# Queries loaded by step, with more places for keys, normalised input and sums, in a two-pass causal attention

**Profiler page.** One profiled execution on the slowest core, in us unless ns is written; L12 is line 12 of the kernel. 1 busy time (PEld: TensorE's weight loads), 2 busy tenths in 40 slices (PEclk: granted clock), 3 DMA queues, 4 the chain that ended last, 5 costly groups with the idle time before them and its releaser, 6 DMA issues.

```text
span 1057.5 us, 17589 instructions
## 1 busy us (share of the span) xinstructions
PE 995.1 (94%) x6792; PEld 492.2 (47%) x6792; DVE 739.3 (70%) x893; ACT 651.8 (62%) x1303; POOL 321.7 (30%) x348
## 2 busy tenths in 40 slices
PE   8879799999999989999999899998999998999988
PEld 7635455444544434534444445444454443444434
DVE  6685867677678886778870367666768888778801
ACT  3324456646567745667777456663667774677785
POOL 6485851147380000183001258135010000110000
PEclk9866969999999979999999899988899997999999
DMA  5756070003610042100004314400700000000000
GB/s 159 139 145 74 31 111 11 13 20 83 99 36 17 1 59 32 42 22 30 2 4 54 47 42 87 65 3 30 111 22 1 2 1 1 12 11 2 1 1 20
DMA packets 35666, 43.46 MB, mean 41 GB/s; under 512 B 9344, under 2 KB 21248, under 8 KB 35584
## 3 DMA queue, kind: packets, MB, share of 16 engines
q1 hardware_dynamic: 35584, 42.35, 21.2%
HBM read 27.13 MB, written 14.68 MB: 40 GB/s over the span
## 4 chain that ended last, share of the span: by engine, by line
PE 80%; ACT 7%; DVE 7%; issue 3%; DMA 1%; POOL 1%; SPq 0%; ACTq 0%; POOLq 0%
PE psO L1333 27%; PE psA L1272 18%; PE psS L1319 17%; ACT prob_sb L956 5%; PE psS L1246 4%; DVE pmax L1085 3%; PE psS L1304 3%; PE psS L1306 2%; DVE pmax L1083 2%; PE psA L1277 2%; DMA q_st<-parts_scratch 1%; PE psS L1253 1%; PE psA L1287 1%; PE psO L1376 1%; ACT oraw_sb L965 1%
## 5 line engine op out<-in xcount | busy, mean ns | idle before, releaser
L956 ACT ACTIVATE prob_sb<-psS 128x512 f32<-128x512 f32 (+2 forms) x1108 | 561.7, 588 | 268.0 <-PE psS L1319 264.9
L1085 DVE TENSOR_REDUCE pmax<-psA 128x2 f32<-128x1024 f32 x384 | 458.6, 1220 | 117.7 <-PE psA L1272 116.6
L1319 PE MATMUL psS<-q_st,k_st 50*128 50x512 f32 (+3 forms) x1232 | 406.7, 440 | 8.4 <-ACT prob_sb L956 7.2
L1272 PE MATMUL psA<-k_st,q_st 48*128 48x512 f32 (+3 forms) x1280 | 371.4, 443 | 32.0 <-DVE pmax L1085 15.0
L1333 PE MATMUL psO<-prob_sb,v_sb 128*32 128x512 f32 (+3 forms) x2560 | 315.0, 566 | 12.5 <-ACT prob_sb L956 8.2
L1272 PEld LDWEIGHTS psA<-k_st,q_st 48*128 48x128 f32 x1280 | 180.7, 200 | 265.3 <-DVE pmax L1085 107.5
L1083 DVE TENSOR_REDUCE pmax<-psA 128x4 f32<-128x512 f32 (+2 forms) x192 | 198.9, 1043 | 97.1 <-PE psA L1277 95.6
L842 POOL TENSOR_SCALAR_AFFINE_SELECT prob_sb<-prob_sb 128x512 f32<-128x512 f32 x128 | 81.1, 636 | 562.9 <-ACT prob_sb L956 562.6
L1319 PEld LDWEIGHTS psS<-q_st,k_st 50*128 50x128 f32 x1232 | 200.2, 196 | 111.6 <-ACT prob_sb L956 101.1
L1333 PEld LDWEIGHTS psO<-prob_sb,v_sb 128*32 128x32 f32 x2560 | 51.6, 110 | 100.4 <-issue 43.1
L1277 PE MATMUL psA<-mask_r,mask_l 64*128 64x64 bf16 (+1 forms) x768 | 83.0, 217 | 0.0
(11 more groups left out here) (104 smaller groups left out, 582.9 us busy)
## 6 DMA issues: line engine op xcount, KB each, us to landing
q_st<-parts_scratch SPq DMA_DIRECT2D x42, 256.0 KB, 12.0
parts_scratch<-parts SPq DMA_DIRECT2D x64, 128.0 KB
k_st<-parts_scratch SPq DMA_DIRECT2D x48, 128.0 KB, 4.6
q_st<-spartT SPq DMA_DIRECT2D x256, 2.0 KB
x_sb<-in_L_attn_x SPq DMA_DIRECT2D x7, 512.0 KB, 4.2
out<-x_sb SPq DMA_DIRECT2D x14, 256.0 KB, 2.2
parts_scratch<-parts SPq DMA_DIRECT2D x32, 64.0 KB
oraw_sb<-in_L_attn_x SPq DMA_DIRECT2D x1, 2048.0 KB, 14.7
```

The lines of the kernel that those rows point to most:

```text
L956: nc.scalar.activation(prob[:, g % DEEP, r0:r0 + hp, s0:CH], bank_at(bank)[:, 0:hp * w].rearrange("p (h s) -> p h s", h=hp), ACT.Exp).then ...
L1085: nc.vector.reduce_max(pmax[:, heads[0]:heads[0] + 3:2, i, q], psA[:, two:two + 2, :], AX.X).then_inc(S["a_free"], 1)
L1272: last = mm(bank[:, k * w:(k + 1) * w], q_st[lo:lo + ROWS, n % (2 * KV), heads[o * per + k] % 2, i * P:(i + 1) * P], k_st[lo:lo + ROWS, sl ...
L1319: last = mm(bank[:, h * w:(h + 1) * w], k_st[lo:lo + FULL, key_slot(n, tile), kv, tile % CT * P:(tile % CT + 1) * P], q_st[lo:lo + FULL, n ...
```

**Timings so far.**

- median of 3 runs: 1062.55 us (1062.13 to 1066.18)
- profiled execution: 1059.53 us, span 1057.5 us
- TensorE busy: 995.1 us (94%)
- VectorE busy: 739.3 us (70%)
- ScalarE busy: 651.8 us (62%)
- GpSimd busy: 321.7 us (30%)
- mean granted TensorE clock: 0.932

**Reference program.**

```python
xn = layernorm(x)
q = rope((xn @ wq).reshape(2, 2048, 16, 16)); k = rope((xn @ wk).reshape(2, 2048, 4, 16))
v = (xn @ wv).reshape(2, 2048, 4, 16)                      # head h uses key head h % 4
scores = einsum('bshd,bthd->bhst', q, k) / 4
attn = softmax(where(tril, scores, -inf))
o = einsum('bhst,bthd->bshd', attn, v).reshape(2, 2048, 256) @ wo
f = real(ifft(einsum('bnd,do->bno', fft(xn), w))) + bias
out = x + o + f
```

**Modification.** Queries are loaded for each step (64 KB for each of six transfers) rather than for each chunk (256 KB), each into one of the same eight places, as soon as the second pass has left the step eight before; each step has its own wait. Keys have six places rather than five, normalised input four rather than three. Room comes from raw sums (six rather than eight), from the values operand (17 columns a head rather than 32), and from the rotation's second buffer, which is now the second half of `parts`. The scheduler's model follows these rules; its other settings are kept.

```diff
-    KS = NJ + 1
+    KS = NJ + 2
+    XS = 4
+    OS = 6
+    TWO = OS * CH // D
...
-    VW = 32
+    VW = HD + 1
+    GW = 32
...
         def run_dma():
-            for cc in list(loads):
+            for job in list(loads):
+                cc = job[1] if job[0] == "kload" else job[1] // KV
                 gate = stored[3 * cc + 2]
-                if cc >= 2:
-                    if len(pv_at) < chunk_begin(cc - 1):
-                        continue
-                    gate = max(gate, pv_at[chunk_begin(cc - 1) - 1])
-                if cc >= KS:
-                    if len(pv_at) < chunk_begin(NJ):
-                        continue
-                    gate = max(gate, pv_at[chunk_begin(NJ) - 1])
+                over = (chunk_begin(NJ) if cc >= KS else 0) if job[0] == "kload" else BEGIN[max(job[1] - 2 * KV + 1, 0)]
+                if len(pv_at) < over:
+                    continue
+                gate = max(gate, pv_at[over - 1] if over else 0.0)
                 if gate <= now:
-                    loads.remove(cc)
-                    issue_dma(gate, ("kload", cc))
-                    issue_dma(gate, ("qload", cc))
+                    loads.remove(job)
+                    issue_dma(gate, job)
...
-            return max(slot_ready(), q_ready.get(A_USES[next_a][1] // KV, big))
+            return max(slot_ready(), q_ready.get(A_USES[next_a][1], big))
...
-            def load_q(cc, t):
+            def load_q(n, t):
+                cc, g = n // KV, n % KV
                 m = 3 * cc + 1 + t
                 sp.wait_ge(stored[m % 2], 16 * (stores_before(m) + 4))
-                if cc >= 2:
-                    sp.wait_ge(S["pv_done"], chunk_begin(cc - 1))
+                if n >= 2 * KV:
+                    sp.wait_ge(S["pv_done"], BEGIN[n - 2 * KV + 1])
...
         def copy_xnT(cc, c):
-                if cc >= 3 and c == 0:
-                    act.wait_ge(S["bank_full"], BANK["e3", cc - 3, 1, 1] + 1)
+                if cc >= XS and c == 0:
+                    act.wait_ge(S["bank_full"], BANK["e3", cc - XS, 1, 1] + 1)
...
         def copy_sums(n):
-                if n >= 2 * KV:
-                    act.wait_ge(S["a_full"], back_job(2 * (n // KV - 2) + 1) + 1)
+                if n >= OS:
+                    act.wait_ge(S["a_full"], back_job(2 * ((n - OS) // KV) + 1) + 1)
...
         def rotate(m, s):
+                other = parts[:, m % 2, 1, :].bitcast(fp32)
...
                 elif s == 1:
                     pool.wait_ge(S["turn_done"], base + 1)
+                    pool.wait_ge(stored[m % 2], 16 * stores_before(m))
-                    nc.gpsimd.tensor_tensor(turn[0:HALF, 1, :], qc[HALF:P, m % 2, :], sin_sb[HALF:P, span], ALU.mult).then_inc(S["turn_done"], 1)
+                    nc.gpsimd.tensor_tensor(other[0:HALF, :], qc[HALF:P, m % 2, :], sin_sb[HALF:P, span], ALU.mult).then_inc(S["turn_done"], 1)
...
         def a_use(v, o):
-                if m == 0 and n == 0 and o == 1:
-                    pe.wait_ge(S["q_first_in"], 96)
-                    pe.wait_ge(k_in[0], 96)
-                elif m == 0 and g == (1 if cc == 0 else 0) and o == 1:
-                    pe.wait_ge(q_in[cc % 2], 96 * (cc // 2 + 1))
-                    pe.wait_ge(k_in[cc % 2], 96 * (cc // 2 + 1))
+                if m == 0 and o == 1:
+                    if n in (0, 1):
+                        pe.wait_ge(q_in[n], 96)
+                    elif n >= KV:
+                        pe.wait_ge(q_in[n % (2 * KV)], 96 * q_loads(n))
+                    if g == 0:
+                        pe.wait_ge(k_in[cc], 96)
...
         def values(g):
-                    last = mm(psO[32 * r:32 * r + VW, s0:CH], v_sb[:, key_slot(n, tile) * CT + tile % CT, n % KV, :], prob[:, g % DEEP, r, s0:CH],
-                              start=(u == 0), stop=(u == len(UNITS[n]) - 1), tile_position=(0, 32 * r))
+                    last = mm(psO[GW * r:GW * r + VW, s0:CH], v_sb[:, key_slot(n, tile) * CT + tile % CT, n % KV, :], prob[:, g % DEEP, r, s0:CH],
+                              start=(u == 0), stop=(u == len(UNITS[n]) - 1), tile_position=(0, GW * r))
```

More of the change, by code:

```diff
@@ L118, in schedule @@
         pool_jobs, dma_jobs = [], []
-        q_ready, xnT_at, x_at = {0: 0.0}, {0: 0.0, 1: 0.0}, {c: 25.0 for c in range(NJ)}
+        k_ready = {}
+        q_ready, xnT_at, x_at = {n: 0.0 for n in range(KV)}, {0: 0.0, 1: 0.0}, {c: 25.0 for c in range(NJ)}
         xn_at, e3_at, turned, adds, outs = {}, {}, {}, {}, {}
@@ L129, in schedule @@
         normed = {}
-        on_at = {}
+        on_at, stats_at = {}, []
         late, ahead = None, 0
@@ L163, in run_pool @@
                         after = pool_free
-                        if step == 3 and m >= 2 and m - 2 in stored:
+                        if step == 0 and m >= 2 and m - 2 in stored:
                             after = max(after, stored[m - 2])
@@ L182, in issue_dma @@
             count = {"shift": 8, "store": 4, "kload": 6, "qload": 6, "out": 1, "x": 1}[job[0]]
-            size = {"shift": 0.01, "store": 0.5, "kload": 0.8, "qload": 1.5, "out": 0.25, "x": 0.5}[job[0]]
+            size = {"shift": 0.01, "store": 0.5, "kload": 0.8, "qload": 0.4, "out": 0.25, "x": 0.5}[job[0]]
             sp_free = start + count * (0.62 if job[0] in ("shift", "store") else 0.45)
@@ L195, in issue_dma @@
                 if m % 3 == 2:
-                    loads.append(cc)
+                    loads.append(("kload", cc))
+                    loads.extend(("qload", n) for n in range(KV * cc, KV * (cc + 1)))
             elif job[0] == "out":
@@ L294, in v_ready @@
                 at = max(at, copied[n - 1] if len(copied) >= n else big)
+            if u == len(UNITS[n]) - 1 and n >= OS:
+                at = max(at, normed.get(((n - OS) // KV, 1), big))
             return at
@@ L303, in stage_ready @@
                 at = xn_at.get(cc, big)
-                if cc >= 3:
-                    at = max(at, e3_at.get((cc - 3, 1, 1), big))
+                if cc == XS - 1:
+                    at = max(at, stats_at[0] if stats_at else big)
+                if cc >= XS:
+                    at = max(at, e3_at.get((cc - XS, 1, 1), big))
             elif job[0] == "qk":
@@ L367, in do_a @@
                     dve += 6.5
+                    stats_at.append(dve + 0.1)
         def do_v():
@@ L548, in attention_fourier_block @@
         xn = sb("xn", [P, CT, D], fp32)
-        xnT = sb("xnT", [P, 3, KC, CH], fp32)
+        xnT = sb("xnT", [P, XS, KC, CH], fp32)
+        x_last = xnT[:, XS - 1, :, :].rearrange("p c s -> p (c s)").rearrange("p (t n) -> p t n", n=D)
         cos_sb = sb("cos_sb", [P, SEQ], fp32)
@@ L595, in attention_fourier_block @@
         stored = (S["stored_0"], S["stored_1"])
-        q_in = (S["q_in_0"], S["q_in_1"])
-        k_in = (S["k_in_0"], S["k_in_1"])
+        q_in = [sem(f"q_in{n}") for n in range(2 * KV)]
+        k_in = [sem(f"k_in{cc}") for cc in range(CHUNKS)]
         shift_in = (S["shift_in_0"], S["shift_in_1"])
@@ L611, in slot_of, with q_loads @@
             return cc % KS
+        def q_loads(n):
+            return n // (2 * KV) + (0 if n % (2 * KV) in (2, 3) else 1)
         def xt(cc, i):
@@ L667, in load_k @@
                         sp.dma_start(k_st[t * HALF + row * HD:t * HALF + (row + 1) * HD, slot_of(cc), :, :].bitcast(fp32),
[L668 to L670 removed]
+                                     scratch[cc, part, D:D + KD, :].rearrange("(g d) s -> d g s", g=KV)).then_inc(k_in[cc], 16)
+            def load_q(n, t):
+                cc, g = n // KV, n % KV
                 m = 3 * cc + 1 + t
                 sp.wait_ge(stored[m % 2], 16 * (stores_before(m) + 4))
[L673 to L674 removed]
+                if n >= 2 * KV:
+                    sp.wait_ge(S["pv_done"], BEGIN[n - 2 * KV + 1])
+                at = slice(t * P + 2 * g * HD, t * P + 2 * (g + 1) * HD)
                 for row, part in enumerate(PART_ROWS):
[L676 to L678 removed]
+                    sp.dma_start(q_st[t * HALF + row * HD:t * HALF + (row + 1) * HD, n % (2 * KV), :, :].bitcast(fp32),
+                                 scratch[cc, part, at, :].rearrange("(h d) s -> d h s", d=HD)).then_inc(q_in[n % (2 * KV)], 16)
             def load_first_q(t, rest):
@@ L724, in _ @@
                     load_first_q(t, rest)
-            sp.dma_start(x_two, x_v[:, BTILES:2 * BTILES, :]).then_inc(S["x_two_in"], 16)
+            sp.dma_start(x_two, x_v[:, BTILES:BTILES + TWO, :]).then_inc(S["x_two_in"], 16)
+            sp.dma_start(x_last, x_v[:, BTILES + TWO:2 * BTILES, :]).then_inc(S["x_two_in"], 16)
             for job in DMA_ORDER:
@@ L808, in rotate @@
                         pool.wait_ge(S["parts_done"], made)
-                    nc.gpsimd.tensor_tensor(turn[:, 0, :], qc[:, m % 2, :], cos_sb[:, span], ALU.mult).then_inc(S["turn_done"], 1)
+                    nc.gpsimd.tensor_tensor(turn[:, :], qc[:, m % 2, :], cos_sb[:, span], ALU.mult).then_inc(S["turn_done"], 1)
                 elif s == 1:
```

(28 more changed lines are left out.)

39 lines of the change are left out of this document (20 added, 19 removed).

**After the run.** The edit saved 4.7% of the run time.

The changed kernel took 1012.6 us (median of 4 runs, 1008.69 to 1018.12) beside 1063.04 us: a ratio of 0.9533, 95% interval 0.9491 to 0.9575. Medians here are over all runs of a kernel, and ratios leave out runs more than 1.5% above the fastest of the same kernel.

A forecast was written before the change was run, and what follows sets the result against it. TensorE, busy 995.1 of 1057.5 us, bounds the kernel; its idle time and lowered clock can be won. About 20 us from two spells plus 5 from the quiet stretch, less 7 at the end: 18 less, 1044 us, range 1022 to 1066.

The forecast's parts named there:

- the pause: About 520 to 590 us: VectorE lacks whole-row reductions, TensorE idles 2.5 us in 25; the change lets the first pass go on.
- two starved spells: Around 735 and 875 us: second pass catches up, ScalarE runs dry, TensorE idles, clock falls; both go, together about 20 us.
- quiet stretch of the pause: From 550 to 600 us, TensorE waiting on second-pass work alone: removing its idle time gives about 5 us.
- longer end without first pass: After the first pass, which ends some 70 us earlier: the stretch where TensorE idles 3.0 us in 30 grows, 7 us back.
- the spell at 735: Around 735 us: expected to go; costs 3.7 + 0.6 us idle and 1.1 + 4.7 us of lost clock.
- the spell at 875: Around 875 us: expected to go; costs 3.0 + 0.9 us idle and 1.3 + 4.6 us of lost clock.
- some four steps further ahead: Sixth chunk: its first pass begins at once and by 600 us is some four steps further ahead than before.
- one debt: Passes out of step: idle time from about 520 to 590 us is paid later in spells around 735 and 875 us.
- narrower values change nothing: Value matmuls: narrower values leave the moving columns as they are; no gain was counted for them.
- many small transfers cost nothing: Query loads: smaller transfers are many more, but their queue is off the path; no cost was counted.
- three new spells of 10 us: Slower case: scheduler prefers the first pass, starving the second; 18 us given up, about 1075 us; chance of slower 0.17.

**Why the prediction was right about the pause and wrong in its size.**

The main cause: in the kernel before, the first pass stood still for want of operands between steps 19 and 20. Queries and keys of the next chunk could be loaded only when the second pass had left step 15. From the end of one step's first pass to the end of the next's passed 67.9 us; with the change it is 18.5 us. What follows the first pass is 51 to 53 us in every kernel measured, so the end comes earlier when the first pass does: it ended 52.2 us earlier, and 49.4 of that were won at this one place. That says where the first pass gained, not what the pause alone is worth. With the old wait for queries put back alone the kernel took 1029.9 us (a pause of 51.4 us), with five places for keys alone 1030.1 (47.2 us), beside 1012.6 for the whole change: 0.9747 and 0.9727 of the time before in place of 0.9533, so each cost about 2 of the 4.7 points. With three places for normalised input alone it took 1057.3 us (there the pause moved to step 24), and with all three put back 1054.9, 0.9923 of the time before. So the leads for queries, keys and input together make 3.9 of the 4.7 points, and none can be left out. The losses do not add up: three places for the input alone cost no less than all three put back. No kernel had one of them added alone to the kernel before; what each would bring by itself is open.

The prediction added up 20 us for two starved spells (stretches in which the second pass has caught up, ScalarE and with it TensorE run dry, and the granted clock falls), 5 us for the quiet stretch of the pause, and took 7 us off for a longer end without first pass: 18 us less, where 50 were measured. Below is TensorE's idle time plus its clock loss ((1 - granted clock) x length) for every stage, bounded by ends of first passes. At these ends the second pass and the side jobs do not stand at the same place in both kernels, so the table says when time was lost and not for which work; it comes from one execution of each, and executions of the changed kernel lay between 1008.69 and 1018.12 us, so terms of three or four us are uncertain.

```
stage (first pass ends of steps)   before: length  lost     after: length  lost     won
start to 3                              101.4     37.2           92.9     31.0      6.2
3 to 7                                   93.7     18.8           99.5     13.6      5.2
7 to 15                                 323.4     23.9          318.5     20.4      3.4
15 to 19                                 31.9      0.5           32.4      0.7     -0.1
19 to 20  (the pause)                    67.9     12.1           18.5      0.1     12.0
20 to 23                                 74.4      2.5           80.3      3.4     -1.0
23 to 25  (the spell at 735)             74.8     18.9           69.9      1.3     17.6
25 to 27                                 67.0      1.9           69.4      1.6      0.3
27 to 31  (the spell at 875)            172.0     14.8          172.9     11.1      3.7
after the first pass                     51.1      4.2           52.7      7.5     -3.2
all                                    1057.5    134.8         1006.9     90.8     44.0
```

The two stages that gained most, before and after (us, then busy time and count of TensorE, its weight loads, VectorE, ScalarE and GpSimd, the granted clock, DMA share, GB/s):

```profile
550.38:618.24 67.86, 61.19 (x411) 31.56 (x409) 18.79 (x25) 41.29 (x87) 12.57 (x20) 0.92 0.32 44
692.65:767.45 74.80, 69.32 (x412) 32.91 (x413) 52.95 (x55) 37.58 (x75) 25.82 (x26) 0.82 0.30 51
...
543.20:561.67 18.47, 18.32 (x157) 8.70 (x157) 16.05 (x19) 13.64 (x28) 1.27 (x2) 1.00 0.01 2
641.99:711.93 69.94, 68.61 (x487) 31.62 (x487) 51.89 (x52) 47.50 (x97) 28.73 (x31) 1.00 0.07 22
```

Term by term beside the forecast:

```
term                                          forecast   measured
the pause (steps 19 to 20)                        5         12.0
the two starved spells                           20         21.3   (17.6 and 3.7)
the end after the first pass                     -7         -3.2
stages up to step 15                              0         14.8
the other stages                                  0         -0.8
TensorE's busy time, counted at full clock        0          6.6
sum (rounded)                                    18         50.6
```

Point by point:

- **That the change removes the pause, and that this makes the kernel faster: right.** The first pass goes on at 543 us in place of about 590. That by 600 us it would be some four steps further ahead was too much: step 21 was over by then, in the kernel before step 19.
- **That the pause was worth 5 us: wrong.** It was worth 12.0, since its end has a lowered clock too.
- **That only the pause, the spells and the end matter: wrong, and the largest miss.** The stages up to step 15, put at nothing, gave 14.8 us, and TensorE's busy time another 6.6.
- **That the two spells give 20 us: right in sum by luck.** About 10 were expected from each; the stage with the one at 735 us gave 17.6 and that with the one at 875 only 3.7. In the first the clock had already fallen once before the spell, between 700 and 720 us (0.78 and 0.54 in two stretches of ten), with TensorE busy 9.52 and 10.00 us in ten; no run shows why:

```profile
700.00:710.00 10.00, 9.52 (x44) 3.92 (x46) 5.70 (x6) 6.41 (x14) 6.33 (x6) 0.78 0.00 0
710.00:720.00 10.00, 10.00 (x42) 4.22 (x35) 3.66 (x4) 3.39 (x7) 1.88 (x2) 0.54 0.08 27
```

- **That pause and later starved spells are one debt: shown in one case, not in another.** The spell at 735 us came back when only the wait for queries was put back (ScalarE 0.25 us in ten, then a granted clock of 0.50). With five places for keys alone it did not: from step 23 to step 25 TensorE idled 1.2 of 72 us at the full clock, though the pause was nearly as long and the loss of time the same. A granted clock of 0.50 is 1.2 of 2.4 GHz; with the old wait for queries it followed ten microseconds with TensorE busy 6.12 us, in the kernel before such with 6.29 and 7.03. The Trainium skill, TensorE: Matmul & The Clock Gate (What's actually happening), tells it this way round, that activity releases a throttled default; these three falls agree in direction, the one between 700 and 720 us does not show it.
- **That the spell at 875 us goes: wrong.** Only 3.7 us of its stage went. The lead, counted from the end of a step's first pass to the end of the second pass of the step before, was 48 us at step 20, 23 at step 24 and 9 at step 28; in the kernel before it was 10 to 12 at all three. While the first pass runs, the second catches up, so a lead won at 560 us has been used up at 820.
- **That the stretch without first pass at the end grows by 70 us and gives 7 us back: wrong.** It was 51.1 us and is 52.7; in six other kernels it lies between 51.0 and 53.3 us. The step of the argument that failed is that the lead would last to the end. Had it lasted, the end would have moved less than the first pass did; since it did not, the end moved with the first pass.
- **That narrower values change nothing: nearly right.** Alone they gave 0.9961, some 4 us, with shorter weight loads (109 to 96 ns) at the same median of 592 ns for a matmul.
- **That many small transfers cost nothing: not contradicted, and not shown by itself.** They land in 2.5 us where the large ones took 12.0. All that is left of the change without its three leads, these and the narrower values among it, gave 0.9923.
- **That three new spells of 10 us, with the 18 us given up, would make 1075 us: the sum does not come out.** 30 us more with nothing won is about 1092; 1075 keeps the 18 us.

My own theory after the result was also too narrow. It put the loss at step 20 alone, expected nothing from the fourth place for input, and expected more than 1037 us with the old wait for queries. The first two are refuted by the 1057.3 us with three places. The third by 1029.9 us: step 20 ended 33 us later than in the whole change, but 13 us of that were made good by step 31. Not settled: how the 14.8 us up to step 15 come about. TensorE lost 80 us there in the kernel before, 65 in the changed one and 62 to 67 in the four kernels with one lead weakened, but 76 with all three undone and 76 with narrower values alone. So most of it needs the leads, though no particular one.

**What to carry to other kernels.**

When two passes over the same data share engines, mark the end of each step in each pass and look for the step at which the leading pass stands; a pause there can be paid later, in starved spells or spread over other stages, so cost it by stages over the whole trace, idle time and lost clock together, and not by the stretch in which it shows. Look for everything that the next step needs (here queries, keys and the normalised input), and give all of it places enough: with queries or keys left short the pause came back, with the input left short it moved to a later step. A lead is worth what it bridges: queries asked for six steps ahead in place of eight lost 1.2 points of the 4.7%, where one step had to wait again.

**What the runs showed of the hardware that was not expected.**

A value matmul with 17 weight columns takes as long as one with 32 in the median (592 ns for both), while its weight load falls from 109 to 96 ns. Transfers of 64 KB, six in a row on one queue, landed in 2.5 us in the median where 256 KB took 12.0: a quarter of the bytes in about a fifth of the time. And after a starved spell of about ten microseconds TensorE ran at a granted clock of 0.50 for as long again or longer: in the kernel before, the stretch from 740 us had TensorE busy 9.39 us in ten at 0.50, so that the clock loss after the spell (5.0 us) was larger than the idle time in it (3.7 us). The clock also fell once, at about 706 us, after ten microseconds in which TensorE had been busy for more than nine.
